# Four graph layers on eight cores: two weights' copies moved behind the last stack of the DMA queue, their rounding moved with them

### What is the reference?

```python
# layer 0: masked attention, 8 heads of 32
q, k, v = heads(x @ Wq + bq), heads(x @ Wk + bk), heads(x @ Wv + bv)
scores = where(adj > 0, einsum(q, k) / sqrt(32), -9e15)
out = merge(softmax(scores) @ v) @ Wo + bo
# layer 1
h = relu(((1 + eps) * x + adj @ x) @ W1 + b1);  out = h @ W2 + b2     # 256 -> 512 -> 256
# layer 2 (its W1, W2 are called V1, V2 in the kernel)
h = (eps * x + adj @ x) @ W1 + b1                                     # 256 -> 1024
out = silu(rmsnorm(h) * rms_weight) @ W2 + b2                         # 1024 -> 256
# layer 3
xn = layernorm(x) * gamma + beta
out = softplus(xn @ W_self + (eye - s_out * adj * s_in) @ xn @ W_neigh)
```

### Which lines change?

The copies of W1 and W2 to scratch memory, and their loads, go from around `stack(it, 0, 1)` to behind `stack(it, 1, 1)` of the first pair. ScalarE rounds W1 at iteration 56 of the stream rather than 36, and W2 at 60 rather than 44. The load of slot 1's adjacency goes in front of V2's second load, and the copy of the second pair's x to scratch memory goes behind the loads of the next pair's adjacency.

```diff
                     spill(it, 0, 1)
+                    stack(it, 0, 1)
+                    spill(it, 1, 1)
+                    stack(it, 1, 1)
                     if it == 1:
-                        sp.dma_start(whole["W1"], W1).then_inc(bounced["W1"], 16)
-                    stack(it, 0, 1)
-                    if it == 1:
-                        sp.dma_start(whole["W2"], W2).then_inc(bounced["W2"], 16)
+                        for name, src in (("W1", W1), ("W2", W2)):
+                            sp.dma_start(whole[name], src).then_inc(bounced[name], 16)
                         load_to_split("W1", w_up[1][1])
                         load_to_split("W2", w_down_hi[1])
-                    spill(it, 1, 1)
-                    stack(it, 1, 1)
                     load_adjT(it, 0)
                     if it == 1:
                         sp.dma_start(whole["V2"], V2).then_inc(bounced["V2"], 16)
                         sp.dma_start(whole["V1"], V1).then_inc(bounced["V1"], 16)
                         load_to_split("V2", w_down_hi[2])
-                        sp.dma_start(xT_dram, x_turned[2:4]).then_inc(xT_bounced, 16)
                         sp.wait_ge(bounced["V1"], 16)
...
                     sp.dma_start(w_down_lo[1][:, :, :].bitcast(F32), chunked(whole["W2"])).then_inc(*down_loaded[1].step("w"))
+                    load_adjT(it, 1)
                     sp.wait_ge(*act_exp.at(it, TILES - 1))
                     sp.dma_start(w_down_lo[2][:, :, :].bitcast(F32), chunked(whole["V2"])).then_inc(*down_loaded[2].step("w"))
...
-                    load_adjT(it, 1)
                     for s in SLOTS if it < PAIRS else ():
...
                     if it == 1:
+                        sp.dma_start(xT_dram, x_turned[2:4]).then_inc(xT_bounced, 16)
...
-                        if (it, i) == (1, 36):
+                        if (it, i) == (1, 56):
                             split_hi("W1", w_up[1][0][:, :, :], w_up[1][1][:, :, :].bitcast(F32), w1_hi)
-                        if (it, i) == (1, 44):
+                        if (it, i) == (1, 60):
                             split_hi("W2", w_down_hi[1][:, :, :], w_down_hi[1][:, :, :].bitcast(F32), w2_hi)
```

### What did one profiled run look like?

How to read it: one execution, slowest core, us unless ns; L and a number is a source line. 1 busy time by engine, 2 the same in 40 slices (tenths; PEclk the granted TensorE clock), 3 DMA queues, 4 the chain that set the end, 5 groups by cost and what they waited for, 6 DMA issues and landing times.

```text
span 490.1 us, 8376 instructions; the slowest of 8 cores (479.2 to 490.1 us)
## 1 busy us (share of the span) xinstructions
PE 444.8 (91%) x2978; PEld 360.7 (74%) x2978; DVE 359.7 (73%) x841; ACT 304.3 (62%) x625; POOL 114.6 (23%) x105
## 2 busy tenths in 40 slices
PE   7789999598999999999998799999899899999990
PEld 6566766466899876989877567667688776989870
DVE  5798988477487665577878988996668754667876
ACT  3459999576466236547656799997574334545652
POOL 1002101001382450110317500000349441002211
PEclk9799999799999999999999999999999999999996
DMA  7499779968600200005099676930700000000002
GB/s 186 160 221 257 209 212 207 290 162 236 248 1 1 66 0 1 0 2 193 2 240 223 138 215 172 227 120 1 237 1 1 0 1 0 1 1 1 1 0 86
DMA packets 29800, 52.98 MB, mean 108 GB/s; under 512 B 2032, under 2 KB 12400, under 8 KB 29680
## 3 DMA queue, kind: packets, MB, share of 16 engines
q1 hardware_dynamic: 29760, 52.45, 40.2%
HBM read 41.96 MB, written 14.68 MB: 116 GB/s over the span
## 4 chain that ended last, share of the span: by engine, by line
PE 66%; DVE 12%; ACT 7%; issue 7%; POOL 4%; DMA 2%; SPq 0%; POOLq 0%; DVEq 0%; ACTq 0%
PE bank L787 13%; PE bank L764 9%; PE bank L938 7%; PE bank L971 6%; PE bank L743 5%; PE bank L927 4%; PE bank L687 4%; PE bank L728 3%; ACT probs L1194 3%; PE bank L746 3%; PE bank L845 2%; DVE masked L1552 2%; PE bank L859 2%; PE bank L809 2%; DMA pT<-in_x_turned 2%
## 5 line engine op out<-in xcount | busy, mean ns | idle before, releaser
L1552 DVE CUSTOM_DVE_ANT_0 masked<-bank,mask 128x512 f32<-128x512 f32 x128 | 86.3, 686 | 25.4 <-PE bank L927 20.8
L1194 ACT ACTIVATE probs<-masked,nmax 128x512 f32<-128x512 f32 x128 | 91.6, 717 | 17.4 <-DVE nmax L1552 17.3
L938 PE MATMUL bank<-ident,probs 128*128 128x128 f32 x512 | 79.6, 280 | 9.5 <-ACT probs L1194 6.5
L938 PEld LDWEIGHTS bank<-ident,probs 128*128 128x128 f32 x512 | 61.2, 143 | 29.2 <-issue 15.6
L1431 DVE TENSOR_TENSOR hid_lo<-hid_z_cat,hid_hi 128x512 fp32r<-128x512 f32 x48 | 42.9, 898 | 38.4 <-ACT hid_z_cat L1101 31.0
L927 PE MATMUL bank<-stk 128*128 128x512 f32 x128 | 61.4, 482 | 7.5 <-issue 5.7
L1186 ACT ACTIVATE pT<-bank 128x512 f32<-128x512 f32 x80 | 46.8, 585 | 12.8 <-PE bank L938 12.3
L1093 ACT ACTIVATE hid_hi<-hid_z_cat,vectors 128x512 fp32r<-128x512 f32 x32 | 23.1, 723 | 32.4 <-PE bank L787 31.7
L764 PE MATMUL bank<-stk,v_hi 128*128 128x512 f32 x128 | 41.4, 404 | 0.0
L1731 POOL TENSOR_SCALAR ve<-mv 128x4 f32<-128x4 f32 x16 | 4.3, 267 | 154.2 <-DVE mv L1357 153.8
L927 PEld LDWEIGHTS bank<-stk 128*128 128x128 f32 x128 | 24.7, 194 | 18.3 <-issue 14.2
(11 more groups left out here) (175 smaller groups left out, 1068.4 us busy)
## 6 DMA issues: line engine op xcount, KB each, us to landing
stk<-qk_parts SPq DMA_DIRECT2D x56, 256.0 KB, 6.7
qk_parts<-adjT_raw SPq DMA_DIRECT2D x8, 512.0 KB, 6.0
adjT_raw<-in_adj_turned SPq DMA_DIRECT2D x4, 1024.0 KB, 9.9
v_lo<-whole_V SPq DMA_DIRECT2D x4, 1024.0 KB, 11.0
qk_parts<-pT SPq DMA_DIRECT2D x6, 512.0 KB, 6.1
probs<-in_adj SPq DMA_DIRECT2D x2, 1024.0 KB, 11.5
pT<-in_adj SPq DMA_DIRECT2D x2, 1024.0 KB, 13.1
res<-in_x SPq DMA_DIRECT2D x4, 512.0 KB, 10.5
```

What stands on the lines that cost most here:

```text
L938: last = pe.transpose(bank[:, k * P:(k + 1) * P], PR[:, t % PROBS, k * P:(k + 1) * P], ident[:, :])
L1194: act.activation(PR[:, i % PROBS, :], SM[:, i % MASKED, :], ACT.Exp, scale=-1.0, bias=NMAX[:, i % MASKED:i % MASKED + 1], accum_out=RS[:, ...
L1552: dve.tensor_tensor_reduce(SM[:, i % MASKED, :], banks[4 + i % SCORE_BANKS][:, :], MASK[s][:, b, :], -float(HD) ** -0.5, 3.0e38, ALU.add, ...
```

### How long did it take before?

| | before |
|---|---|
| time, median of 3 (lowest, highest) | 507.32 us (490.88, 530.73) |
| time of the profiled execution | 491.98 us |
| span of its slowest core, which the profile shows | 490.1 us |
| spans of its 8 cores | 479.2 to 490.1 us |
| PE busy, DVE busy, ACT busy | 444.8, 359.7, 304.3 us |
| chain that ended last: PE, DVE, ACT, issue | 66%, 12%, 7%, 7% |
| ScalarE's rounding of W1, of W2 | 1.04 us at 74.0 us, 1.06 us at 83.2 us |
| median from issue to landing: copies of W1 and W2, one `stk` transfer of 256 KB | 10.6 us, 6.7 us |

### Faster or slower?

Faster: a run takes 0.61% less time than it did.

| | before | after |
|---|---|---|
| median of the executions of this comparison (lowest, highest; 8 each) | 491.86 us (489.62, 533.95) | 488.19 us (486.32, 526.38) |
| ratio after / before, 95% interval | | 0.9939 [0.9912, 0.9966] |
| time of the profiled execution | 491.98 us | 487.98 us |
| span of its slowest core | 490.1 us (core 2) | 486.2 us (core 1) |

The medians are over all executions. The ratio leaves out disturbed ones, in which the cores of one die ran at a lower clock; it says 0.61% faster, 3.0 us of 490.

The account below looks back on a forecast made before the run. TensorE was taken to bound the changed stretch, turning out score tiles whenever the stacked parts are in place. 492.0 - 5.15 (idle) - 1.0 (low clock) + 0.5 (later transfers) gave about 486 us, range 481 to 503.

Parts of the forecast that it names:

- the weights held up the queue: In front of slot 1's last spill and stack: weights not needed before the layers block the queue roughly 4 us; TensorE idles 5.15 us.
- the low clock behind the idle time goes too: Behind TensorE's idle time at slot 1's last 16 tiles: granted clock 0.54 for 6.3 us, about 1 us lost, removed.
- the later transfers still come in time: Layers behind the stream: W1, W2, slot 0's adjacency, V2 and V1 slide but meet their consumers; 0.5 us allowed.
- The sum, 5.15 + 1.0 - 0.5 us off the time: Whole kernel: idle time and low clock removed, less the allowance for later transfers, takes 492.0 us to about 486 us.
- the likeliest of the three cases: Whole kernel's time within 2% of before: chance 0.70, against 0.22 for faster and 0.08 for slower by over 2%.
- The way named for the other side: Iteration 56 and adjacency rounding: late weight transfers stall ScalarE, TensorE's clock falls; 6 us return with 4 more, 496 us or more.

### Why was the prediction right on the mechanism and too high on the gain?

**What the change did.** It made the kernel 0.3% to 0.6% faster (ratios 0.9939 [0.9912, 0.9966] and 0.9972 [0.995, 0.9995] in two comparisons, 3.0 and 1.4 us). The main cause: the DMA queue no longer stops for the landed copy of W2 before it issues the last spill and stack of slot 1 (the parts of q and k written to scratch memory, and read back for the last 16 of the 64 tiles of the attention stream). In the profile before, on the slowest core, this put the stack at 75.4 us, its last transfer landed at 91.04 us, and TensorE stood for 5.15 us until then; after, the stack is at 66.3 us on the slowest core, all of it has landed by 79.4 us, and the stream takes 84.3 to 84.6 us on every core (84.7 to 92.1 before), counted from its first exponential to the rounding of x behind it. With only the W2 load put behind the stack, both copies left where they were, and the adjacency load and x copy moved as in the change, the kernel took 487.66 us beside 487.64 us with the whole change and 488.94 us before (ratio 0.9978 [0.9956, 1.0]). The copies' traffic also delays the stack, by up to 5 us in that kernel, but not past the moment at which TensorE wants it; in the kernel before with 1 MB more of it in front, the copy of V2, it does, and that kernel is slower than before (1.0075 [1.0044, 1.0106]).

**That the weights held up the queue: right.** The prediction put the spill at about 65 us and the stack at about 70 us of the profile, some 5 us earlier each. Measured from the first exponential, the spill went from 42.6 us on that core to 34.7, and the stack from 48.3 to 39.3 us: 8 and 9 us earlier. The prediction had kept a first part of the spill waiting for the last projection, though the queue issues it as soon as its own part is ready. It also had the stack wait until slot 0's tiles release its buffer; the buffer is released by slot 1's first 16 tiles, and what the stack waited for, before and after, was the landing of the spill (66.19 us, the stack at 66.25).

**That the low clock behind the idle time goes too: right, but it was worth more than the 1 us put on it.** The granted clock was 0.54 for 6.3 us behind the 5.15 us of idle time; after the change it is 1.00 from 86 to 111.5 us on the slowest core. Four tiles took 1.28 us each there. The same score tile and transposes take 0.23 + 0.44 us at the full clock, so four tiles lost 2.4 us, an estimate, and with the 5.15 us that makes the 7.6 us by which this core's stream was over 84.5 us. With V2's copy in front, a wait of 5.65 us made a stream 8.2 us longer in the same way.

**That the later transfers still come in time: right for this change, but not for the reason given.** The forecast allowed 0.5 us, from the room of each consumer. ScalarE rounded W1 at 97.4 us and W2 at 102.1 us, where 97 and 101 were forecast, without a wait. W1 and W2 were issued at 70.7 us, copied by 83.0 and loaded by 89.9 (75, 88 and 95 in the forecast), and slot 0's adjacency slid by 3 us, not 8. But with the move of W1 and W2 alone, slot 1's adjacency load took up to 17.6 us to land, the layers lost 5.8 us on one core (2.9 and 4.3 us on two others), and the kernel was 0.6% slower than before (1.006 [1.0032, 1.0089]). Issuing the adjacency load ahead of V2's second load is what turned this to 0.9965 (the x copy still at its old place). The forecast took no gain or loss from the half of the change that decides its sign, the places of the adjacency load and of the copy of x; alone, that half is worth nothing (0.9987 [0.9969, 1.0005]).

**The sum, 5.15 + 1.0 - 0.5 us off the time: the step that failed.** The mechanism was right and the term mis-sized: 5.65 us were forecast, 3.0 us were measured, and 1.4 us the second time. The prediction took the stall of one core in one execution for a part of every execution's time. Two things cut it down. First, the stall is seldom that long: seven of the eight cores in the same profile had streams of 84.7 to 87.8 us, and in two more executions with the old order of W1 and W2 (the rounding alone moved, and the second half alone moved) the longest streams were 86.3 and 86.6 us. Second, the slowest of eight cores is a maximum, and the other delays of a core stay in it. An estimate shows both: with every stream set to 84.5 us, and all else of each core as it was, the slowest core of the profile before falls from 490.1 to 484.6 us, 5.5 us and close to the forecast; in the two other executions it falls by 0.0 and 0.6 us, as the slowest core there owed its time to other delays. The two measured gains, 3.0 and 1.4 us, lie between.

What makes a core slow now is a late start of its stream (the first exponential comes 23.8 to 28.8 us after the span's start in the profile after) and the wait at the second pair's start (up to 3.8 us in that profile, 6.1 us in another); the kernel in which the W2 load alone was moved had no stall and was no faster (1.0007 [0.9982, 1.0033]), the slowest core of its profile having lost 6.1 us there. That wait is for a stack too: in the profile after, the last of its eight transfers takes 8.6 to 9.4 us to land on the five cores that lose nothing there and 9.9 to 10.5 us on the three that lose 1.3 to 3.8 us, and where TensorE stood for 2.76 us the granted clock is 0.64 for the next 4.7 us. Why the transfer takes longer on some cores was not tried.

The time lay in the range, 481 to 503 us, and within 2%, the likeliest of the three cases. The way named for the other side was that the weights and then the adjacency come late, and the stall returns there. Half of it is what the kernel did when the second half of the change was left out: slot 1's adjacency came late, the weights did not.

### What carries over to other kernels?

A wait in an in-order DMA queue delays all that is behind it: put a two-step transfer's second step behind everything that is needed sooner, and then follow the transfers that slide back, since the gain turned into a loss of 0.6% until slot 1's adjacency was issued ahead of a load that was wanted later. Before a stall is priced, look at it on all cores: where the metric is the slowest of eight, take the stall out of every core's time and see which core is slowest then (by estimate 5.5 us of the 7.6 here), and do it for more than one execution (0.0 and 0.6 us in two others). When a half of a change brings nothing alone, the other half may still need it.

### What did the runs show of the hardware that was not expected?

- The landing time of a 1 MB load behind other loads of the same queue went from 5.1 to 17.6 us over these profiles with what stood ahead of it, for the same instruction and size.
- The same order of W1 and W2 gave streams of 84.6 to 92.1 us over cores and executions. With the stop for W2's copy taken out they were 84.3 to 85.5 us in every profile taken: most of the spread came from one wait (not core 4's 87.8 us).
- The granted clock can fall to the lower of its two levels (1.2 GHz) behind a short gap. On core 0 after the change TensorE was busy for 0.63 us of the 2.5 us before 108.5 us, and in the next 3.5 us the granted clock is 0.51; the piece of layers there takes 17.1 us rather than 15.6. Core 6 had the same gap (0.64 of 2.5 us) and stayed at 1.00. The rows of core 0 by stretch, in which the dip is spread over both:

```profile
100.00:110.00 10.00, 8.13 (x76) 6.03 (x76) 7.04 (x24) 8.59 (x23) 1.42 (x2) 0.92 0.72 177
110.00:114.00 4.00, 4.00 (x27) 2.77 (x20) 1.82 (x3) 1.05 (x2) 2.00 (x1) 0.76 0.87 287
```

Between none and four cores of a profile lose 1.5 us so, not always the same ones.
